# Attention's mask moved from a TensorE product into VectorE's row-maximum pass

### What does this kernel compute?

```python
# x: 16 images, x_txt: 16 x 128 ids; tokens: 16 x (256 image rows + 128 text rows) x 256
h = edge_magnitude(x)                                    # 3x3 Scharr filters
h = concatenate([h, ((U * s) @ Vt)[x_txt]], axis=1)      # U is 25000 x 64
y = layernorm(h)                                         # attention: 16 heads of 16
q, k, v = y @ Wq.T + bq, y @ Wk.T + bk, y @ Wv.T + bv
scores = einsum('bqhd,bkhd->bhqk', q, k) * 0.25
scores = where((j <= i) & (j >= i - 128), scores, -10000.0)
h = h + ((softmax(scores) + 1e-9) @ v) @ Wo.T + bo
h = h + keep_three_quarters(layernorm(h), gelu(... @ w_block))   # 288 of 384 rows
h = h + circulant_state_space(layernorm(h))              # B_w, eigenvalues, C_w
h = h + shared_ffn(layernorm(h)) + top2_of_8_experts(layernorm(h))
```

### What was edited?

The mask product goes. Instead of one reduction, VectorE runs two tensor_tensor_reduce passes per unit, one per head: each adds the mask (now float32, in SBUF) to the scores, negates, writes the result to `prob`, and accumulates the minimum into `mx`. A memset of one element stands ahead of them. ScalarE takes the exponentials in place from `prob`. The wait for the transpose of the unit three before moves from ScalarE to VectorE, and TensorE's score product waits for the pass of unit s-2 instead of its exponentials. The text rows of U, gathered before for all items at the start, are gathered one item at a time by GpSimd, between the dispatch and the chain's first deviations. The powers at the start use `st` for scratch and no longer wait for the stacks; the router's split moves into the first sequence.

```diff
-                    pe.wait_ge(exp_done.sem, exp_done.at(b, max(s - 1, 0)))
+                    pe.wait_ge(max_done.sem, max_done.at(b, max(s - 1, 0)))
                     dst = ps[:, s % 2, :].rearrange("p (h k) -> p h k", h=2)[:, :, c0:2 * P]
-                    pe.matmul(dst, ident_bf[:], mask_bf[:, :, c0:2 * P], start=True, stop=False)
-                    pe.matmul(dst, qs[:, r, m, i * P:(i + 1) * P], ks[:, r, :, m, keys], start=False, stop=True
+                    pe.matmul(dst, qs[:, r, m, i * P:(i + 1) * P], ks[:, r, :, m, keys], start=True, stop=True
                               ).then_inc(scores_done.sem, 1)
...
                     dve.wait_ge(scores_done.sem, scores_done.at(b, s + 1))
-                    dve.tensor_reduce(mx[:, s % 2], sc, AX_X, ALU.max, negate=True).then_inc(max_done.sem, 1)
+                    dve.wait_ge(turned.sem, turned.at(b, max(s - PB + 1, 0)))
+                    dve.memset(gap[:, s % 2:s % 2 + 1], 0.0)
+                    for hh in range(HG):
+                        ins = dve.tensor_tensor_reduce(prob[:, s % PB, hh, w], sc[:, hh], mask[:, w], -1.0, 3.0e38,
+                                                       ALU.add, ALU.min, mx[:, s % PB, hh:hh + 1])
+                    ins.then_inc(max_done.sem, 1)
...
                     act.wait_ge(max_done.sem, max_done.at(b, s + 1))
-                    act.wait_ge(turned.sem, turned.at(b, max(s - PB + 1, 0)))
                     for hh in range(HG):
-                        ins = act.activation(prob[:, s % PB, hh, w],
-                                             ps[:, s % 2, hh * 2 * P + w.start:(hh + 1) * 2 * P], ACT.Exp,
-                                             bias=mx[:, s % 2, hh:hh + 1])
+                        ins = act.activation(prob[:, s % PB, hh, w], prob[:, s % PB, hh, w], ACT.Exp,
+                                             bias=mx[:, s % PB, hh:hh + 1], scale=-1.0)
...
+            def gather_text(b):
+                pool.wait_ge(ub_ready.sem, ub_ready.at(b - 1, 1))
+                pool.tensor_copy(id_col[:], ids[:, bass.ds(b, 1)]).then_inc(id_ready.sem, 1)
+                pool.wait_ge(id_ready.sem, id_ready.at(b - 1, 1))
+                pool.sem_inc(pool_go.sem, 1)
+                pool.indirect_dma_start(u_rows[:], None, t["U"], bass.IndirectOffsetOnAxis(id_col[:, 0:1], axis=0)
+                                        ).then_inc(u_gathered.sem, 16)
...
-            def sequence(b, att, late, chain, head):
+            def sequence(b, att, late, chain, head, ahead):
                 if late and att:
                     dispatch(b - 2)
+                if ahead:
+                    gather_text(b + 2)
                 if chain:
                     if att:
                         chain_deviations(b - 1, 1)
...
-            act.wait_ge(u_gathered.sem, u_gathered.at(0, 16 * (NB - 1)))
             sequence(0, True, False, False, True, first=True)
...
                     if first and s == 1:
                         eigenvalues()
-                        for pair in range(PAIRS):
-                            dve.wait_ge(stacked[pair].sem, stacked[pair].at(b, stacked[pair].per))
...
                     if first and s == CONV:
+                        split_router()
                         split_shared()
```

More of the change, by code:

```diff
@@ L99, in build @@
         ident_bf = sb("ident_bf", [P, P], BF16)
-        mask_bf = sb("mask_bf", [P, 2, 2 * P], BF16)
+        mask = sb("mask", [P, 2 * P])
+        gap = sb("gap", [P, 2])
         ones9 = sb("ones9", [P, P])
@@ L120, in build @@
         ids = sb("ids", [P, NB], I32)
-        u_all = sb("u_all", [P, NB, R])
+        id_col = sb("id_col", [P, 1], I32)
+        u_rows = sb("u_rows", [P, R])
         spare = sb("spare", [P, 1])
@@ L193, in build @@
         sumv = room("sumv", [P, D])
-        mx = room("mx", [P, 2, HG])
+        mx = room("mx", [P, PB, HG])
         prob = room("prob", [P, PB, HG, 2 * P])
@@ L292, in build @@
         ids_loaded = dma_signal("ids_loaded", 0)
-        u_first = dma_signal("first_u_gathered", 0)
-        u_gathered = dma_signal("u_gathered", 0)
+        u_gathered = dma_signal("u_gathered", 16)
+        id_ready = signal("text_id_ready", 1)
         ub_zeroed = signal("ub_zeroed", 0)
@@ L605, in _ @@
         def _(pool):
[L606 to L609, removed]
+            def gather_text(b):
[5 more added lines that the diff above has]
+                                        ).then_inc(u_gathered.sem, 16)
             pool.wait_ge(ids_loaded.sem, ids_loaded.at(0, 16))
-            gather_text(0, u_first)
+            pool.indirect_dma_start(u_rows[:], None, t["U"], bass.IndirectOffsetOnAxis(ids[:, 0:1], axis=0)
+                                    ).then_inc(u_gathered.sem, 16)
             pool.wait_ge(band_ready.sem, band_ready.at(0, 1))
@@ L718, in sequence @@
                     residual(b + 1)
-            for b in range(1, NB):
-                gather_text(b, u_gathered)
+            gather_text(1)
             residual(0)
             pool.wait_ge(slots_cleared.sem, slots_cleared.at(0, 48))
-            sequence(0, True, False, False, True)
+            sequence(0, True, False, False, True, True)
             pool.wait_ge(late_loaded.sem, late_loaded.at(0, NLATE))
[L726 to L731, removed]
+            sequence(1, True, False, True, True, True)
+            with pool.Fori(2, NB - 2) as b:
+                sequence(b, True, True, True, True, True)
+            sequence(NB - 2, True, True, True, True, False)
+            sequence(NB - 1, True, True, True, False, False)
+            sequence(NB, False, True, True, False, False)
+            sequence(NB + 1, False, True, False, False, False)
             def gather_rows(j, n):
@@ L784, in _ @@
                 act.dma_start(dst[:], src).then_inc(loaded.sem, 16)
-            act.wait_ge(u_first.sem, u_first.at(0, 16))
             act.wait_ge(ub_zeroed.sem, ub_zeroed.at(0, 1))
@@ L790, in text_rows @@
                 act.wait_ge(uT_ready.sem, uT_ready.at(b, 0))
-                act.activation(ub[:, 0:R], u_all[:, bass.ds(b, 1), :], ACT.Copy).then_inc(ub_ready.sem, 1)
+                act.wait_ge(u_gathered.sem, u_gathered.at(b, 16))
+                act.activation(ub[:, 0:R], u_rows[:], ACT.Copy).then_inc(ub_ready.sem, 1)
             def magnitude(b, i):
@@ L1009, in constants @@
                 dve.tensor_copy(ident_bf[:], ident[:])
-                for j in range(2):
-                    ins = dve.tensor_copy(mask_bf[:, j], mask_f[:])
-                ins.then_inc(set_up.sem, 1)
+                dve.tensor_copy(mask[:], mask_f[:]).then_inc(set_up.sem, 1)
                 dve.tensor_scalar(bq[:], bq[:], SCALE, None, ALU.mult).then_inc(set_up.sem, 1)
@@ L1049, in powers @@
                 link(dve.tensor_scalar(nim, im, -1.0, None, ALU.mult), setup_step, 0)
-                dve.tensor_scalar(rot[:, 0, 0:m], turn[:, 0, 0:m], re, None, ALU.mult)
-                dve.tensor_scalar(rot[:, 1, 0:m], turn[:, 0, 0:m], im, None, ALU.mult)
+                dve.tensor_scalar(st[:, 0, 0:m], turn[:, 0, 0:m], re, None, ALU.mult)
+                dve.tensor_scalar(st[:, 1, 0:m], turn[:, 0, 0:m], im, None, ALU.mult)
                 dve.tensor_tensor(w2, im, im, ALU.mult)
@@ L1054, in powers @@
                 dve.scalar_tensor_tensor(out=turn[:, 0, n:n + m], in0=turn[:, 1, 0:m], scalar=nim,
-                                         in1=rot[:, 0, 0:m], op0=ALU.mult, op1=ALU.add)
+                                         in1=st[:, 0, 0:m], op0=ALU.mult, op1=ALU.add)
                 link(dve.scalar_tensor_tensor(out=turn[:, 1, n:n + m], in0=turn[:, 1, 0:m], scalar=re,
-                                                   in1=rot[:, 1, 0:m], op0=ALU.mult, op1=ALU.add), setup_step, 0)
+                                                   in1=st[:, 1, 0:m], op0=ALU.mult, op1=ALU.add), setup_step, 0)
                 dve.tensor_scalar(im, den, 2.0, None, ALU.mult)
@@ L1142, in split_shared @@
                 dve.wait_ge(sw1_rounded.sem, sw1_rounded.at(0, 1))
-                dve.tensor_tensor(sw1_lo[:], sw1, sw1_hi[:], ALU.subtract)
+                dve.tensor_tensor(sw1_lo[:], sw1, sw1_hi[:], ALU.subtract).then_inc(shared_split.sem, 1)
             def split_router():
+                dve.wait_ge(late_loaded.sem, late_loaded.at(0, NLATE))
                 link(dve.tensor_copy(rw_hi, rw[:]), setup_step, 0)
-                dve.tensor_tensor(rw_lo, rw[:], rw_hi, ALU.subtract).then_inc(shared_split.sem, 1)
+                dve.tensor_tensor(rw_lo, rw[:], rw_hi, ALU.subtract)
             def turned_rests(b):
@@ L1488, in _ @@
             sequence(0, True, False, False, True, True, first=True)
-            dve.wait_ge(late_loaded.sem, late_loaded.at(0, NLATE))
-            split_router()
             sequence(1, True, False, True, True, True)
```

### What did one profiled run look like?

One profiled execution on the slowest core, in us unless ns is written; L12 is line 12 of the kernel. 1 busy time (PEld: TensorE's weight loads), 2 busy tenths in 40 slices (PEclk: granted clock), 3 DMA queues, 4 the chain that ended last, 5 costly groups with the idle time before them and its releaser, 6 DMA issues.

```text
span 2071.2 us, 45656 instructions
## 1 busy us (share of the span) xinstructions
PE 1918.9 (93%) x14039; PEld 1626.8 (79%) x14120; DVE 1358.2 (66%) x3782; ACT 1066.4 (51%) x2510; POOL 782.1 (38%) x1269
## 2 busy tenths in 40 slices
PE   3679999999999999999999999888999999999997
PEld 3456777777777777777777777667999999999997
DVE  4657676777777777777777767654665565555653
ACT  0346455555555554555655655541664554655643
POOL 4012333343243233332432432324454454545544
PEclk8789999999999999999999999999999999999999
DMA  4320220211202212112122021111532232323222
GB/s 133 82 53 26 62 55 23 69 43 41 69 23 61 59 32 54 52 32 69 32 52 67 24 61 38 24 57 36 164 89 45 41 89 46 85 44 89 46 44 40
DMA packets 81092, 116.58 MB, mean 56 GB/s; under 512 B 20964, under 2 KB 61508, under 8 KB 78724
## 3 DMA queue, kind: packets, MB, share of 16 engines
q1 hardware_dynamic: 54372, 84.16, 15.1%
q0 software_dynamic: 23360, 27.91, 8.0%
q10 hardware_dynamic: 3312, 3.94, 0.6%
HBM read 51.58 MB, written 26.71 MB: 38 GB/s over the span
## 4 chain that ended last, share of the span: by engine, by line
PE 63%; issue 12%; DVE 11%; POOL 9%; ACT 2%; DMA 1%; POOLq 1%; ACTq 1%; DVEq 0%
PE ps L1956 14%; PE ps L1764 7%; PE ps L1968 5%; PE ps L1969 5%; PE ps L1967 5%; PE ps L1635 4%; POOL slot_rows L695 4%; PE ps L1607 3%; PE ps L1692 3%; PE ps L1712 2%; PE ps L1684 2%; PE ps L1754 2%; PE ps L1815 2%; PE ps L1777 2%; PE ps L1749 2%
## 5 line engine op out<-in xcount | busy, mean ns | idle before, releaser
L838 ACT ACTIVATE prob<-ps,mx 128x256 f32<-128x256 f32 (+1 forms) x768 | 294.3, 441 | 204.3 <-DVE mx L1194 198.6
L957 ACT ACTIVATE hid_hi<-ps,b 128x256 fp32r<-128x256 f32 x408 | 203.4, 499 | 286.3 <-PE ps L1956 286.3
L1194 DVE TENSOR_REDUCE mx<-ps 128x2 f32<-128x512 f32 (+1 forms) x384 | 227.6, 597 | 161.9 <-PE ps L1684 140.4
L1537 DVE TENSOR_TENSOR hid_lo<-hid_full,hid_hi 128x256 fp32r<-128x256 f32 x408 | 171.5, 425 | 145.7 <-ACT hid_full L960 142.0
L830 ACT ACTIVATE pT<-ps 128x512 f32<-128x512 f32 (+1 forms) x384 | 202.0, 531 | 120.3 <-PE ps L1692 79.4
L751 POOL DMA_INDIRECT result<-yb,idx_o x102 | 177.2, 1737 | 172.5 <-DVE yb L1554 150.7
L1967 PE MATMUL ps<-w_hi,hid_hi 128*128 128x256 f32 x816 | 233.5, 286 | 0.0
L1969 PE MATMUL ps<-w_hi,hid_lo 128*128 128x256 f32 x816 | 229.4, 281 | 0.0
L1968 PE MATMUL ps<-w_lo,hid_hi 128*128 128x256 f32 x816 | 229.3, 281 | 0.0
L1692 PE MATMUL ps<-ident,prob 128*128 128x128 f32 x1280 | 208.3, 277 | 6.2 <-ACT prob L838 6.0
L1684 PE MATMUL ps<-ks,qs 96*128 96x512 f32 (+1 forms) x384 | 201.3, 524 | 4.2 <-ACT prob L838 4.2
(11 more groups left out here) (310 smaller groups left out, 4244.0 us busy)
## 6 DMA issues: line engine op xcount, KB each, us to landing
w_raw<-in_w SPq DMA_DIRECT2D x16, 1024.0 KB
xin<-in_x SPq DMA_DIRECT2D x32, 384.0 KB
ks<-k_hi SPq DMA_DIRECT2D x256, 48.0 KB, 2.1
qs<-q_hi SPq DMA_DIRECT2D x120, 96.0 KB, 2.2
ks<-k_lo SPq DMA_DIRECT2D x128, 48.0 KB, 2.1
xn_rows<-xc SPq DMA_DIRECT2D x16, 384.0 KB, 2.5
result<-h SPq DMA_DIRECT2D x16, 384.0 KB
qs<-q_lo SPq DMA_DIRECT2D x60, 96.0 KB, 2.2
```

The source lines that it names most:

```text
L838: ins = act.activation(prob[:, s % PB, hh, w], ps[:, s % 2, hh * 2 * P + w.start:(hh + 1) * 2 * P], ACT.Exp, bias=mx[:, s % 2, hh:hh + 1])
L957: act.activation(hid_hi[:, f], ps[:, f % 4, 0:CHUNK], ACT.Gelu_apprx_tanh, bias=b1[half][:, f:f + 1])
L1194: dve.tensor_reduce(mx[:, s % 2], sc, AX_X, ALU.max, negate=True).then_inc(max_done.sem, 1)
```

### How fast was the old version?

| | |
|---|---|
| time, median of 3 | 2071.47 us (2069.86 to 2071.95) |
| profiled execution: time, span | 2072.98 us, 2071.2 us |
| busy share, PE / DVE / ACT / POOL | 93% / 66% / 51% / 38% |
| 60-180 us: PE, DVE, ACT, POOL busy | 87.49, 76.46, 56.24, 11.85 us of 120 |
| 180-1420 us: the same | 1169.57, 901.18, 666.45, 432.28 us of 1240 |
| 832-900 us: the same | 65.86, 50.10, 37.45, 20.31 us of 68 |
| granted clock, 180-1420 us | 0.99 |

### What did the forecast say?

The prediction took TensorE to bound the attention sequences: -73 us shed, +42 for the waits behind GpSimd, +8 for VectorE, -8 at the start, -31 us in sum. It forecast 2040 us, range 2010 to 2070.

### What happened to the run time?

Run time went up by 0.78%.

The kernel after takes 2088.6 us (2085.0 to 2090.88) against 2071.71 us before: ratio 1.0078, interval 1.0062 to 1.0094. It is slower by 17 us. The profiled execution has a span of 2089.1 us.

What follows compares the result with a forecast made beforehand.

Steps and rivals of the forecast that it cites:

- TensorE is the bound, and sheds 73 us: In the sixteen sequences of attention TensorE is the bound; without the mask products it sheds 73 us, 4.5 per sequence.
- The gather's place in the chain: Copy and gather on GpSimd lengthen TensorE's wait by 1.5 to 2 us; about 3 us per sequence given back, 42 us.
- VectorE's price: Two passes with memset cost about 0.9 us per wide unit; later VectorE results lose 0.5 us per sequence, 8 us.
- The strongest rival: The two passes run at 0.6 us each and VectorE becomes the bound, about 2095 us; slower had chance 0.11.
- The start-up: The start no longer waits for fifteen gathers and the stacks, which may give 5 to 10 us back.
- The sum: Over the whole kernel, -73 + 42 + 8 - 8 = -31 us, for a forecast of 2040 us.

### Why was the prediction wrong?

The main cause is where the text gather was put. With the same gather moved from between GpSimd's dispatch and the chain's deviations to the end of GpSimd's sequence, and nothing else changed, the kernel took 2055.5 us, 33 us less than the 2088.6 us of the kernel after. A steady sequence took 81.8 us and no longer 85.35. What is left of the change is a gain of 17 us against before, and it is the start's and not the mask's: in that kernel the first score product comes 14.6 us earlier and the first two sequences take 5.5 us less, while a steady sequence takes 81.8 us where it took 81.9. With the gathers all at the start as before and the rest of the change kept, the kernel took 2054.7 us, but 10 us of that gain lie in the expert stage, whose code is the same; up to the last score product it was 7 us ahead of the kernel before.

**"TensorE is the bound, and sheds 73 us": this step failed.** A busy share of 65.9 in 68 us was read as a bound. The 4.5 us per sequence that TensorE sheds with the mask product are worth 1.0 us where the clock is the same, and nothing on average. With the gathers at the start, no mask at all and the single reduction the kernel took 2052.4 us. Its sequences take 80.9 us at the full clock, against 81.9 before, but five of twelve have stretches of low clock and take 82.5 or 84.1, so that the average is 81.9. With the gather in the chain and the attention unit of before the kernel took 2083.4 us; with the mask product left out of it 2092.9 us, at 85.5 and 85.3 us per sequence. (Most of the difference between these two times lies in the expert stage: up to the last score product it is 4 us.) What TensorE sheds ahead of its wait for the chain of the item before is lost in that wait, as the prediction had it. That chain goes through GpSimd and VectorE. Its first deviations of a sequence begin 23.2 us after the first score product, before and with the mask left out alike, and the normalised rows are transposed at 28.3 us in both. Behind this wait, too, only 0.9 us of the saving show up to unit 20, and 0.1 us from there to the end of the sequence. That the later waits for the chain (state space, second deviations) hold the rest is argued; no run took one of them away.

**The gather's place in the chain: the wait was right, the clock behind it was missing.** I counted 1.5 to 2 us of wait per sequence. The wait is 1.8 us: the rows that TensorE waits for are transposed 29.9 us into a sequence, where it is 28.0 with the gathers at the start. But a typical sequence grows by 3.4 us (81.7 to 85.1), in a comparison that has no TensorE saving in it, since both kernels have the passes. The other 1.6 us are the clock. TensorE is idle for 2.8 us instead of 0.9, and in most sequences the granted clock of the next 4 us is 0.57 instead of 1.00. From the transposed rows to unit 20 of the attention such a sequence takes 23.6 us; a sequence of the same kernel with the same wait and the full clock behind it takes 21.9, and 83.5 us in all. Filling the wait with products was no remedy. The clock stayed at 1.00 behind it, but ten of twelve sequences then had low clock elsewhere, the rows were transposed 0.6 to 2.0 us later still, and that kernel took 2097.5 us.

**VectorE's price: the pass right, the loss a little larger.** I estimated about 0.8 us for two wide passes with their accumulator reads. The trace shows the second pass starting 0.35 us after the first, so 0.7 us for the two. I counted 0.5 us lost per sequence. At the full clock it is 0.8: 81.7 us with the passes against 80.9 with the single reduction, both without the mask product and with the gathers at the start. The whole kernels differ by 2 us only (2054.7 and 2052.4), as the second loses more to the clock. The strongest rival, VectorE as the bound, did not come true: its passes are shorter than the 0.6 us it asked for, and its busy share in the sequences is the same 73% as before (901.2 and 905.7 us of 1240).

**The start-up: right in direction, too small.** I counted 5 to 10 us. The first score product came 12.4 us earlier, and with the gathers put back at the start that was gone (65.98 us). It varies by 2 to 3 us between kernels that share this part. The first two sequences took another 7.3 us less. They also did with the attention unit of before put back (153.3 us instead of 163.0) and with the gathers put back (154.0), so neither of these is the reason. That it is the dropped waits for the stacks is argued from the diff; they were not tried alone.

**The sum.** For one steady sequence at 81.9 us, measured: 1.0 less for the mask product, 0.8 more for the passes, 1.8 more for the wait, 1.6 more for the clock, together 85.1 us. The prediction had 4.5 less, 0.5 more and 3 more, and no term for the clock. Over the kernel, up to the last score product: -12.4 us at the start, -7.3 in the first two sequences, +38 in the others.

### What carries over to other kernels?

An engine that is busy 95% of the time is the bound only if it does not wait at the joints of the loop: look for the one wait that recurs in every pass, follow it back, and add work to no engine on that path, however short. A small piece of work can often stand in the same engine's idle time instead; here the same 2 us of GpSimd in each sequence cost 33 us in all or nothing, by their place. A longer wait of TensorE is to be priced with the clock that the next microseconds get, read from a stretch of a few us behind it. Where the clock varies between the passes of a loop, compare passes at the same clock: the average of this loop hid a saving of 1.0 us.

### What did the hardware show that I had not expected?

- The granted clock can fall after quite short idle stretches. With 2.8 us idle of 4 it was 0.57 over the next 4 us in most sequences of the kernel after, yet 1.00 in the sequence that begins at 209.22 us, after 2.9 us idle. In the kernel with the gathers at the start 1.3 us idle of 4, ending 17 us into a sequence, were followed by 0.58 in one sequence and by 1.00 in nine others. What picks the sequences stays open. Such a stretch costs 1.4 to 1.7 us of a sequence. Over the whole run the mean hardly shows it (0.969 against 0.977).
- Exponentials from SBUF, in place, are slower than from PSUM: 501 against 475 ns for 256 columns (the kernel with the old unit and the same gather), 392 against 365 ns for 128. The Trainium skill, "VectorE: DVE Perf Modes", section on the TRN2 errata, has ScalarE's fixed part larger with an SBUF source than with a PSUM one; these rows agree in sign. What it costs the kernel was not tried alone; it is part of the 0.8 us that the passes cost per sequence.
- The expert stage, whose code is the same in all kernels, takes 620 us in some builds and 610 us in others. The down products in it take 282 ns in three kernels (the one with the gathers at the start, the same without mask and passes, and the one with the attention unit of before and the gather in the chain) and 286 ns in the other five. The kernel after first, the one with the gathers at the start second, 1480-2040 us:

```profile
L1972 PE MATMUL ps<-w_hi,hid_hi 128*128 128x256 f32 x756 | 216.2, 286 | 0.0
```

```profile
L1967 PE MATMUL ps<-w_hi,hid_hi 128*128 128x256 f32 x768 | 216.4, 282 | 0.0
```

  What decides it was not tried. It adds or takes 10 us in comparisons across the two groups. Without it the kernel with the gathers at the start would take about 2065 us, and the one with the gather at the end of GpSimd's sequence, with its shorter start-up, would be clearly ahead of it. The 5 us between the kernel after and the one with the unit of before and the same gather are less than this effect. The 33 us of the main cause are not touched by it, as both kernels take 620 us there.
